# Attention over a graph's edges: output rows finished in 64-node windows inside the edge loop, with a shift matmul carrying shared nodes on

**Profiler page.** One profiled execution on the slowest core, in us unless ns is written; L12 is line 12 of the kernel. 1 busy time (PEld: TensorE's weight loads), 2 busy tenths in 40 slices (PEclk: granted clock), 3 DMA queues, 4 the chain that ended last, 5 costly groups with the idle time before them and its releaser, 6 DMA issues.

```text
span 2257.7 us, 33129 instructions
## 1 busy us (share of the span) xinstructions
PE 1488.5 (66%) x9062; PEld 1240.9 (55%) x9062; DVE 930.1 (41%) x1971; ACT 354.0 (16%) x771; POOL 1643.6 (73%) x1705
## 2 busy tenths in 40 slices
PE   7996656666666656675565667665765566666667
PEld 4665555555555555555455555555655555555556
DVE  6335434343434343443434343434344343434343
ACT  4421111111111111111111111111111111111110
POOL 5547777777777777777777777777777777777772
PEclk9669787777777776668888776677678887777775
DMA  5323323332332323233322323233333333332232
GB/s 158 111 84 93 84 77 83 79 81 78 83 82 78 83 78 83 77 83 78 83 79 81 81 80 82 78 83 78 82 79 83 78 83 78 83 80 81 81 80 78
DMA packets 149755, 188.56 MB, mean 84 GB/s; under 512 B 64925, under 2 KB 118410, under 8 KB 149616
## 3 DMA queue, kind: packets, MB, share of 16 engines
q0 software_dynamic: 53472, 109.27, 18.9%
q1 hardware_dynamic: 96245, 79.12, 12.3%
q10 hardware_dynamic: 24, 0.00, 0.0%
HBM read 175.43 MB, written 12.82 MB: 83 GB/s over the span
## 4 chain that ended last, share of the span: by engine, by line
POOL 49%; issue 19%; DVE 12%; DMA 10%; PE 7%; ACT 1%; POOLq 1%; DVEq 1%; SPq 0%; ACTq 0%
POOL kv L364 49%; DMA kv<-kv_table,idx_slot 10%; DVE msg L691 3%; DVE prod L682 3%; DVE logits L686 3%; PE bank L801 3%; DVE prod L674 2%; PE wide L949 1%; ACT weight L504 1%; PE bank L800 1%; DVE clipped L688 1%; PE wide L790 1%; DVE idx_slot L625 1%; PE wide L801 1%; DVEq L625 0%
## 5 line engine op out<-in xcount | busy, mean ns | idle before, releaser
L364 POOL DMA_INDIRECT kv<-kv_table,idx_slot x1640 | 1590.4, 970 | 520.1 <-issue 473.9
L879 PE MATMUL wide<-onehot,msg 128*64 128x64 f32 x3328 | 342.7, 281 | 731.0 <-DVE acc L707 724.7
L879 PEld LDWEIGHTS wide<-onehot,msg 128*64 128x64 f32 x3328 | 306.2, 189 | 777.0 <-DVE acc L707 769.2
L625 DVE COPY idx_slot<-src_idx 128x8 uint32 (+1 forms) x212 | 40.6, 194 | 858.3 <-DMA kv<-kv_table,idx_slot 858.2
L869 PE MATMUL bank<-w_edge,attrT 128*128 128x128 f32 x1664 | 320.5, 352 | 0.0
L869 PEld LDWEIGHTS bank<-w_edge,attrT 128*128 128x128 f32 x1664 | 273.5, 249 | 71.4 <-issue 71.4
L494 ACT COPY attrT<-wide 128x512 f32<-128x512 f32 x208 | 121.9, 586 | 1037.5 <-PE wide L861 1033.7
L906 PE MATMUL bank<-q_win,onehotT 128*128 128x128 f32 x1664 | 277.1, 322 | 1.9 <-DMA q_win<-q_table 1.9
L906 PEld LDWEIGHTS bank<-q_win,onehotT 128*128 128x128 f32 x1664 | 260.3, 238 | 2.2 <-issue 2.2
L861 PE MATMUL wide<-ident,attr 128*128 128x128 f32 x832 | 216.5, 411 | 1.4 <-issue 1.4
L894 PE MATMUL wide<-ident,onehot 128*128 128x128 f32 x832 | 196.8, 384 | 0.0
(11 more groups left out here) (89 smaller groups left out, 526.6 us busy)
## 6 DMA issues: line engine op xcount, KB each, us to landing
attr<-in_edge_attr SPq DMA_DIRECT2D x208, 256.0 KB
kv<-kv_table,idx_slot POOLq DMA_INDIRECT x1640
q_win<-q_table SPq DMA_DIRECT2D x416, 16.0 KB
kv_table<-kv_out SPq DMA_DIRECT2D x10, 560.0 KB
q_table<-q_out SPq DMA_DIRECT2D x10, 280.0 KB
out<-x_sb SPq DMA_DIRECT2D x5, 448.0 KB
x_sb<-in_x SPq DMA_DIRECT2D x3, 560.0 KB
x_sb<-in_x SPq DMA_DIRECT2D x1, 1120.0 KB
```

The costliest lines, as they stand in the source:

```text
L364: pool.indirect_dma_start(kv[k][:, t, :], None, kv_table, bass.IndirectOffsetOnAxis(idx_slot[k][:, t:t + 1], 0)).then_inc(kv_gathered[k], 16)
L879: last = nc.tensor.matmul(sum_ps[0:F, block * WINDOW:(block + 1) * WINDOW], messages[:, g, half, :], hot[:, g, half, :], start=g == 0 and ...
```

**Starting point.**

| | us |
|---|---|
| median of 3 runs | 2274.9 (2263.34 to 2292.16) |
| the profiled execution, its time | 2259.53 |
| its span, first to last instruction | 2257.7 |
| GpSimd (POOL) busy | 1643.6 (73%) |
| TensorE (PE) busy | 1488.5 (66%) |
| VectorE (DVE) busy | 930.1 (41%) |
| ScalarE (ACT) busy | 354.0 (16%) |

**Task.**

```python
h = jnp.maximum(_layernorm(x, axis=-1), 0.0)
Qh = (h @ WQ + bQ).reshape(n, H, D)
Kh = (h @ WK + bK).reshape(n, H, D)
Vh = (h @ WV + bV).reshape(n, H, D)
Eh = (edge_attr @ WE + bE).reshape(-1, H, D)
score = Kh[src] * Qh[dst] * inv_sqrt_d * Eh
score = jnp.exp(jnp.clip(score.sum(-1, keepdims=True), -5.0, 5.0))
msg = Vh[src] * score
wV = jax.ops.segment_sum(msg, dst, num_segments=n)
return x + wV.reshape(n, H * D)
```

**Patch.** The two halves of a block are summed as rows (node x feature): the first group's window in PSUM partitions 0 to 63, the second's in 64 to 127. A node shared by two successive windows is carried on: ScalarE copies each finished window to SBUF (`carry`), and a further matmul with a 64 x 64 shift matrix, built by VectorE for each step from the difference of the two window starts, adds its rows to the next window's. VectorE adds the rows of x, loaded by SyncE for each window, and SyncE stores the two windows of a block four blocks later, each store waiting until the one before has landed. Windows overlap, and the later store holds the fuller sum. Ahead of the loop the output is filled with x by one DMA from DRAM to DRAM, and SyncE waits for it after it has queued the first Q and x windows. Window starts are clamped to 12436, and a search for falling starts is added to the test for the second form. GpSimd clamps the starts, and waits for their load, ahead of its second chunk of the normalisation; its loop over chunks is unrolled. `acc` and the transposes stay for the second form alone.

```diff
-    q_table = nc.dram_tensor("q_table", (N + WINDOW, F), FP32).ap()
+    q_table = nc.dram_tensor("q_table", (N, F), FP32).ap()
...
+            def load_x(base, s):
+                for half in range(HALVES):
+                    sp.dma_start(x_win[s][half * WINDOW:(half + 1) * WINDOW, :], x[bass.ds(base[half], WINDOW), :]).then_inc(x_win_loaded[s], 16)
+            def window_bases(sup):
+                return [sp.value_load(base_i[0:1, bass.ds(HALVES * sup + h, 1)], min_val=0, max_val=N - WINDOW) for h in range(HALVES)]
+            def store_window(sup, s, half, base, first):
+                if half == 0:
+                    sp.wait_ge(win_added, sup + 1)
+                    sp.sem_inc(store_begun, 1)
+                if not (first and half == 0):
+                    sp.wait_ge(win_stored[1 - half], 16 * (sup + half))
+                sp.dma_start(out[bass.ds(base, WINDOW), :], out_win[s][half * WINDOW:(half + 1) * WINDOW, :]).then_inc(win_stored[half], 16)
+            def loads(sup, first_edge, k, store, first=False):
+                s = k % 2
+                if store:
+                    done = window_bases(sup - STORE_LAG)
+                    store_window(sup - STORE_LAG, s, 0, done[0], first)
+                base = window_bases(sup)
                 sp.wait_ge(attrT_done, sup - 1)
-                load_attr(first_edge, k % 2)
+                load_attr(first_edge, s)
                 sp.wait_ge(qe_done, sup - 1)
-                load_q(base, k % 2)
-            sp.wait_ge(base_loaded, 32)
-            first_bases = [sp.value_load(base_i[0:1, g:g + 1], min_val=0, max_val=N - 1) for g in range(2 * HALVES)]
-            sp.wait_ge(pad_stored, 16)
+                load_q(base, s)
+                if store:
+                    store_window(sup - STORE_LAG, s, 1, done[1], first)
+                sp.wait_ge(win_added, sup - 1)
+                load_x(base, s)
+            sp.wait_ge(base_clamped, 1)
+            first_bases = [sp.value_load(base_i[0:1, g:g + 1], min_val=0, max_val=N - WINDOW) for g in range(2 * HALVES)]
             for s in range(2):
                 sp.wait_ge(q_stored[s], 32 * (NCHUNK // 2))
+            sp.dma_start(out.rearrange("n f -> (n f)").rearrange("(k e) -> k e", k=64),
+                         x.rearrange("n f -> (n f)").rearrange("(k e) -> k e", k=64)).then_inc(out_filled, 16)
             for s in range(2):
                 load_q(first_bases[s * HALVES:(s + 1) * HALVES], s)
+                load_x(first_bases[s * HALVES:(s + 1) * HALVES], s)
+            sp.wait_ge(out_filled, 16)
...
+                for k in range(UNROLL):
+                    loads(UNROLL + k, (UNROLL + k) * SUPER, k, True, k == 0)
+                with sp.Fori(2, NITER - 1) as i:
                     for k in range(UNROLL):
-                        loads(UNROLL * i + k, (UNROLL * i + k) * SUPER, k)
+                        loads(UNROLL * i + k, (UNROLL * i + k) * SUPER, k, True)
                 for k in range(UNROLL):
                     sup = NSUPER - UNROLL + k
-                    loads(sup, sup * SUPER if sup < NSUPER - 1 else TAIL, k)
+                    loads(sup, sup * SUPER if sup < NSUPER - 1 else TAIL, k, True)
+                for sup in range(NSUPER - STORE_LAG, NSUPER):
+                    done = window_bases(sup)
+                    for half in range(HALVES):
+                        store_window(sup, sup % 2, half, done[half], False)
+                sp.wait_ge(win_stored[0], 16 * NSUPER)
+                sp.wait_ge(win_stored[1], 16 * NSUPER)
...
+            pool.wait_ge(base_loaded, 32)
+            nc.gpsimd.tensor_scalar(base_i[:], base_i[:], float(N - WINDOW), None, ALU.min).then_inc(base_clamped, 1)
...
-            with pool.Fori(1, NCHUNK // 2) as i:
-                part = bass.ds(i - 1, 1)
+            for i in range(1, NCHUNK // 2):
+                part = slice(i - 1, i)
                 scale(2 * i, 0, True)
                 pool.wait_ge(dst_loaded, 48)
+                nc.gpsimd.tensor_scalar(row_base[:, part], dst_rows[:, part, 0], float(N - WINDOW), None, ALU.min).then_inc(row_based, 1)
                 nc.gpsimd.tensor_copy(dst_f[:, part, :], dst_rows[:, part, :]).then_inc(dst_cast, 1)
                 scale(2 * i + 1, 1, True)
+                pool.wait_ge(row_based, i)
                 pool.wait_ge(dst_cast, i)
-                nc.gpsimd.tensor_tensor(rel_rows[:, part, :], dst_f[:, part, :], dst_f[:, part, 0:1].to_broadcast([GP, 1, GROUP]),
+                nc.gpsimd.tensor_tensor(rel_rows[:, part, :], dst_f[:, part, :], row_base[:, part, None].to_broadcast([GP, 1, GROUP]),
                                         ALU.subtract).then_inc(rel_cast, 1)
...
+            def carry_on(sup):
+                for half in range(HALVES):
+                    act.wait_ge(win_summed, HALVES * sup + half + 1)
+                    rows = slice(half * WINDOW, (half + 1) * WINDOW)
+                    nc.scalar.copy(carry[rows, :], win_ps[rows, :]).then_inc(carried, 1)
             with act.If(any_outside(act) < 1):
                 for k in range(UNROLL):
                     turned(k, k, k >= 2)
                     if k > 0:
                         weights(k - 1, k == 1)
+                        carry_on(k - 1)
...
+            dve.wait_ge(base_clamped, 1)
+            nc.vector.tensor_copy(base_f[:], base_i[:]).then_inc(base_cast, 1)
+            nc.vector.memset(ones_row[:], 1.0).then_inc(base_cast, 1)
+            dve.wait_ge(base_cast, 2)
+            nc.vector.tensor_tensor(base_rise[:], base_f[:, 1:], base_f[:, 0:NGROUP - 1], ALU.subtract).then_inc(rise_found, 1)
+            dve.wait_ge(rise_found, 1)
+            nc.vector.tensor_reduce(least_rise[:], base_rise[:], AX.X, ALU.min).then_inc(rise_found, 1)
+            dve.wait_ge(rise_found, 2)
+            dve.wait_ge(outside_found, 1)
+            nc.vector.scalar_tensor_tensor(out=outside[0:1, :], in0=least_rise[:], scalar=0.0, in1=outside[0:1, :],
+                                           op0=ALU.is_lt, op1=ALU.add).then_inc(outside_found, 1)
...
-            def add_sums(sup, first, base=None):
-                base = base or window_starts(sup)
-                dve.wait_ge(sums_done, sup + 1)
-                for half in range(HALVES):
-                    if not first or half:
-                        dve.wait_ge(added, HALVES * sup + half)
-                    win = acc[0:F, bass.ds(base[half], WINDOW)]
-                    nc.vector.tensor_tensor(win, win, sum_ps[0:F, half * WINDOW:(half + 1) * WINDOW], ALU.add).then_inc(added, 1)
...
+            def build_shift(sup, first):
+                if not first:
+                    dve.wait_ge(win_summed, HALVES * sup)
+                nc.vector.tensor_scalar(shift[0:WINDOW, :], iota_w[0:WINDOW, :], step[0:WINDOW, bass.ds(sup, 1)], None, ALU.is_equal).then_inc(shift_built, 1)
+                if not first:
+                    nc.vector.tensor_scalar(shift[WINDOW:P, :], iota_w[WINDOW:P, :], step[WINDOW:P, bass.ds(sup - 1, 1)], None, ALU.is_equal).then_inc(shift_built, 1)
+            def add_x(sup, s, loads, stored):
+                dve.wait_ge(win_summed, HALVES * (sup + 1))
+                dve.wait_ge(carried, HALVES * (sup + 1))
+                dve.wait_ge(x_win_loaded[s], 32 * loads)
+                if stored:
+                    dve.wait_ge(win_stored[1], 16 * (sup - 1))
+                nc.vector.tensor_tensor(out_win[s][:], win_ps, x_win[s][:], ALU.add).then_inc(win_added, 1)
...
                         build_onehot(sup, k, True)
+                        add_x(sup - 2, k % 2, UNROLL // 2 * i + k // 2, True)
+                        build_shift(sup - 1, False)
                         before = (k - 1) % UNROLL
                         messages(sup - 1, i, before, before % 2, before)
-                        add_sums(sup - 2, False)
...
             def sum_messages(sup, k, first):
+                lower, upper = slice(0, WINDOW), slice(WINDOW, P)
                 pe.wait_ge(msg_done, sup + 1)
                 if not first:
-                    pe.wait_ge(added, HALVES * sup)
-                sum_by_node(msg[k % 2], onehot[k], True)
+                    pe.wait_ge(win_added, sup)
+                    pe.wait_ge(carried, HALVES * sup)
+                    pe.wait_ge(shift_built, HALVES * sup + 1)
+                else:
+                    pe.wait_ge(shift_built, 1)
+                for g in range(G):
+                    last = nc.tensor.matmul(win_ps[lower, :], onehot[k][:, g, 0, :], msg[k % 2][:, g, 0, :], start=g == 0, stop=first and g == G - 1)
+                if not first:
+                    last = nc.tensor.matmul(win_ps[lower, :], shift[upper, :], carry[upper, :], start=False, stop=True)
+                last.then_inc(win_summed, 1)
+                for g in range(G):
+                    if g == G - 1:
+                        pe.wait_ge(carried, HALVES * sup + 1)
```

(137 more changed lines are left out.)

1 line of the change is left out of this document (removed).

**Forecast.** The prediction took GpSimd issuing gathers to bound the loop, at 10.1 us a block, unchanged. About 20 us saved at the end against 15 us added (13 copy of x, 2 search) gave -5 us: 2270 us, range 2248 to 2300.

**Outcome.** New time over old: 1.0212, so slower.

The changed kernel took 2319.6 us in the median of 10 runs (2306.8 to 2342.86), the kernel before 2263.97 us, in the median of 10 as well. The ratio is 1.0212, 95% interval 1.017 to 1.0255; it compares the means of the runs in the fast state, 2317.6 and 2269.4 us, and so leaves out 2342.86 here and 2297.65 before. The change made the kernel slower, though the interval leaves open whether by more than 2%. 2270 us was forecast, with a range of 2248 to 2300.

A forecast was written before the change was run, and what follows sets the result against it.

The forecast's parts named there:

- The loop keeps its pace, for the change leaves the gathers alone: Loop: eight gathers make 10.1 us for a block of 1024 edges; the changed work still fits, so the pace stays.
- the chain of messages, sum, carry and add: Loop: messages (3.6 us), then their sum, the carry and the add make some 8 us, under the gathers' 10.1.
- The strongest way to the other side: Loop: 256 more packets of 256 B per block stretch 1664 gathers by 20 ns each, adding 33 us; time near 2303.
- About 20 us are saved at the end: End: 27 us of transposes, last add and store give way to carry and add (about 1.5 us) and two 2.8 us stores.
- 13 us lost to the copy of x: Start: the 3.2 MB copy holds the queue about 12.5 us ahead of the first query windows; GpSimd waits for messages.
- The forecast's 2 us: Added time: 2 us for the search for falling bases.
- where the forecast had 15: Added time: 13 us lost through the copy of x plus 2 us for the search for falling bases.
- 5 us less: Whole kernel: -20 + 15 = -5 us, so 2270 us.

**Why the prediction was wrong.**

The main cause of the slower time is this: the change put VectorE's one-hot build, whose operands both lie in SBUF, directly behind the message product and so, in nearly every block, across the start of one of GpSimd's gathers, which then takes 1.41 us instead of 0.94. With the same kernel building its one-hot from numbers in PSUM, and nothing else altered, the time fell from 2319.6 to 2243.3 us, below the 2267 us that the kernel before took in the same runs.

- **"The loop keeps its pace, for the change leaves the gathers alone": the step that failed.** That GpSimd's gathers bound the loop was right, and the chain of messages, sum, carry and add did fit under them. But a block went from 10.18 to 10.39 us, 41.5 us over 201 blocks. Costing VectorE's operations by their length was not enough: off the critical path as they were, they set when the engine on it could begin. The trace of before held the hint: 50 gathers from 1000 to 2000 us began in a build and took 1.14 us in the mean, 36 began in the message product and took 1.06, and the others took 0.95.
- **How the build holds the gather off.** A gather that begins with 0.6 us of the build left takes 0.47 us more; with 0.3 us left, 0.17 more; with 0.1 left, none. From 0.2 us left on, it ends about 0.82 us after the build, however early in the build it began. Products with one operand in PSUM lengthened no gather. The Trainium skill, "SBUF — State Buffer", section "Who interferes with whom", states that a VectorE instruction with two SBUF inputs contends with a GpSimd instruction that reads SBUF, and one with at most one SBUF input doesn't, outside certain modes; a gather takes its row numbers from `idx_slot` in SBUF, and the runs agree: 1.41 us with the numbers in SBUF, 0.95 us with them in PSUM.
- **How much of it is the order.** In the kernel before, the window adds ahead of the messages, so that the build follows the product at once, cost 24 us (2289.3 against 2265.8), half of the loop's loss. The other half goes with a steadier rhythm: in the changed kernel the product begins 0.45 to 0.65 us after a gather's start in 95 of 96 blocks, in the kernel before in 45 of 98. What steadies it wasn't isolated; putting the adds behind the messages in the changed kernel, meant to part the two, tied the loads to the adds and took 2542.9 us.
- **The strongest way to the other side, 20 ns more on each gather by added packets, 2303 us.** The size was near (25 ns, 41.6 us), the reason wrong. With all the added loads and stores in place and the numbers in PSUM, the mean gather was 948 ns, less than the 970 of the kernel before.
- **"About 20 us are saved at the end": right.** From the last gather's landing wait to the end the time fell from 35.8 to 15.8 us.
- **"13 us lost to the copy of x": right in mechanism and size.** The first Q windows landed 12.88 us after their release instead of 2.25, and GpSimd waited 16.35 us ahead of the first reused buffer; without the copy it waited 3.14. (The first gather into a reused buffer began at 174.51 us before; 176.09 is the second.)
- **Missed: the clamp of the window starts.** GpSimd waits for their load ahead of its second chunk, 16.76 us, and TensorE's second chunk moved from 20.79 to 32.87 us. With the clamp put behind the scaling that chunk began at 20.18 us, and the kernel took 2308.0 us, 11.6 less. The forecast's 2 us were for the search for falling starts alone, which no run isolates. With the loop and the end as profiled, 27 us (by the means of the runs) to 34 us (by the medians) go to the start, where the forecast had 15; the copy of x and the clamp make some 25 of them.
- **The base.** The 2270 us were counted as 5 below 2274.9, the median of three runs of the kernel before; in ten runs it was 2264.0. The change was forecast at 5 us less and measured at 55.6 more.

With the one-hot numbers in PSUM in both kernels, the changed one took 2243.3 us and the one before 2252.2. These 9 us of gain lie close to the 5 that the forecast had for the whole change, and that is luck: between the profiles of the two, the start is 23 us longer, the end 20 us shorter, and the loop, which the forecast left as it was, 22 us shorter. In part that is the message product, which still catches gathers in the kernel before (40 from 1000 to 2000 us, against 4). In part it is the gathers that begin in no VectorE operation: 0.955 us there, 0.946 in the changed kernel, 14 us over 1608 of them. Why these differ isn't known.

**What to carry to other kernels.**

Where GpSimd's indirect gathers bound a loop, VectorE's operations with both operands in SBUF belong in the count, by what they run across and not by their own length: look in the timeline for gathers that take longer than the rest, and at what VectorE does as they begin. Moving one operand to PSUM took 76 us off the time here, for one copy ahead of the loop. A reordering that looks free on an idle engine can put such an operation on the same beat as the gathers in every block; and a wait put ahead of an early stage "because the data must be there" is best moved to just ahead of its first use.

**What the runs showed of the hardware.**

- A gather that begins during a 128x512 f32 operation of VectorE with two SBUF operands, with 0.2 us or more of it left, ends about 0.82 us after that operation: 1.41 us with 0.6 us of it left, against 0.94 to 0.95 us otherwise. A gather that began before the operation isn't lengthened, and neither is one that begins in a 64 x 64 `tensor_scalar` from SBUF (the shift build: 0.945 us, 51 cases).
- TensorE's rate in the first stage differs from execution to execution. In the profile before, a pair of projections into K and V took 1.22 us up to the one that began at 26.50 us, and 0.70 from the one at 27.89 us on; in the profile after, 1.22 us up to the last, at 113.97 us; in the profile of the changed kernel with the numbers in PSUM, 0.70 from 74.28 us on. The granted clock is given as 1.00 at either rate there, ahead of the trace's first record of it as well as behind. That record stands where the rate rises: at 27.6 us before, at 74.1 with the numbers in PSUM, and at 211.6 us after, behind the whole stage. So ahead of the first record the level can't be read from the granted clock, and is read from the pairs. In the profile after, TensorE had been idle for 13.62 us ahead of its second chunk; with the clamp moved, and no such idle time, the pairs took 1.22 us as well, up to 58.39 us. In the kernel before with the numbers in PSUM, whose first stage has no such wait either, the 0.70 us came from 69.92 us on. What decides it stays open.
